# Channel attention over 16 images: a shorter table for the opening, weights loaded behind image 0, and a gram with high and low parts side by side

**Profile.** One profiled execution on the slowest core, in us unless ns is written; L12 is line 12 of the kernel. 1 busy time (PEld: TensorE's weight loads), 2 busy tenths in 40 slices (PEclk: granted clock), 3 DMA queues, 4 the chain that ended last, 5 costly groups with the idle time before them and its releaser, 6 DMA issues.

```text
span 1440.6 us, 23426 instructions
## 1 busy us (share of the span) xinstructions
PE 1368.6 (95%) x7531; PEld 1179.4 (82%) x7531; DVE 1031.8 (72%) x2239; ACT 873.8 (61%) x1385; POOL 2.2 (0%) x12
## 2 busy tenths in 40 slices
PE   4669999999999999999999999999999999999999
PEld 3557888888888888888888888888888888888887
DVE  4686777877677886777777776787767778776642
ACT  4445566765657566575665756566565657656454
POOL 0000000000000000000000000000000000000000
PEclk9778999999999999999999999999999999999999
DMA  9211445454444545344453534445354454543223
GB/s 323 93 44 66 132 133 169 140 177 130 143 159 139 168 140 170 121 150 144 157 170 119 177 118 159 147 154 176 109 166 143 132 168 140 176 131 112 79 99 128
DMA packets 109752, 205.40 MB, mean 143 GB/s; under 512 B 10032, under 2 KB 11184, under 8 KB 109616
## 3 DMA queue, kind: packets, MB, share of 16 engines
q1 hardware_dynamic: 108288, 201.37, 43.3%
q10 hardware_dynamic: 1328, 2.36, 0.5%
HBM read 103.03 MB, written 100.66 MB: 141 GB/s over the span
## 4 chain that ended last, share of the span: by engine, by line
PE 83%; DVE 9%; issue 4%; ACT 2%; DMA 1%; DVEq 0%; SPq 0%; ACTq 0%
PE main L373 16%; PE main L375 16%; PE main L374 16%; DVE pooled L827 4%; PE bank_f L417 3%; PE bank_f L485 3%; PE bank_c L373 2%; PE bank_c L375 2%; PE bank_c L374 2%; PE bank_d L373 2%; PE bank_d L375 2%; PE bank_d L374 2%; PE gram_b L375 2%; PE gram_b L374 2%; PE bank_d L485 1%
## 5 line engine op out<-in xcount | busy, mean ns | idle before, releaser
L626 ACT ACTIVATE staged<-main,small 128x512 f32<-128x512 f32 x384 | 265.2, 691 | 352.2 <-PE main L375 351.9
L373 PE MATMUL main<-x_hi,m_hi 128*128 128x512 f32 x1152 | 471.4, 409 | 2.9 <-ACT staged L626 1.5
L375 PE MATMUL main<-x_hi,m_lo 128*128 128x512 f32 x1152 | 451.4, 392 | 0.0
L374 PE MATMUL main<-x_lo,m_hi 128*128 128x512 f32 x1152 | 450.3, 391 | 0.0
L814 DVE SCALAR_TENSOR_TENSOR x_lo<-xs,small,x_hi 128x1536 fp32r<-128x1536 f32 x128 | 232.3, 1815 | 144.8 <-ACT x_hi L617 144.8
L827 DVE TENSOR_REDUCE pooled<-xs 128x384 f32<-128x1536 f32 x128 | 223.4, 1746 | 46.3 <-DMA xs<-x 38.7
L375 PEld LDWEIGHTS main<-x_hi,m_lo 128*128 128x128 f32 x1152 | 216.2, 188 | 48.0
L373 PEld LDWEIGHTS main<-x_hi,m_hi 128*128 128x128 f32 x1152 | 217.0, 188 | 44.2 <-issue 2.6
L374 PEld LDWEIGHTS main<-x_lo,m_hi 128*128 128x128 f32 x1152 | 217.2, 189 | 39.8
L617 ACT ACTIVATE x_hi<-xs,small 128x1536 fp32r<-128x1536 f32 x128 | 201.5, 1574 | 0.0
L638 ACT ACTIVATE squares<-xs,small 128x1536 bf16<-128x1536 f32 x128 | 200.9, 1569 | 0.0
(11 more groups left out here) (178 smaller groups left out, 2019.1 us busy)
## 6 DMA issues: line engine op xcount, KB each, us to landing
xs<-x SPq DMA_DIRECT2D x128, 768.0 KB, 5.5
y<-staged SPq DMA_DIRECT2D x384, 256.0 KB, 4.0
xs<-L_conv_qk_w ACTq DMA_DIRECT2D x1, 1152.0 KB, 7.6
xs<-L_conv_v_w ACTq DMA_DIRECT2D x1, 576.0 KB, 11.5
xs<-L_conv_proj_w ACTq DMA_DIRECT2D x1, 576.0 KB, 13.1
small<-L_conv_temperature SPq DMA_DIRECT2D x4, 0.4 KB, 8.8
small<-L_conv_qk_b SPq DMA_DIRECT2D x2, 1.5 KB, 7.0
small<-L_conv_v_b SPq DMA_DIRECT2D x1, 1.5 KB, 5.1
```

The source lines that it names most:

```text
L373: nc.tensor.matmul(dst, lhs[0], rhs[0], start=start, stop=False, skip_group_check=skip)
L374: nc.tensor.matmul(dst, lhs[0], rhs[1], start=False, stop=False, skip_group_check=skip)
L375: return nc.tensor.matmul(dst, lhs[1], rhs[0], start=False, stop=stop, skip_group_check=skip)
L626: nc.scalar.activation(staged[:, u % STAGES, :], main_bank[u % 3][:, :], ACT.Identity, bias=bias[:, NT * s.parity + o:NT * s.parity + o + ...
```

**Old kernel.**

| what | value |
|---|---|
| time, median of 3 | 1442.44 us (1441.19 to 1442.44) |
| profiled execution, its own time / its span | 1442.54 us / 1440.6 us |
| PE busy | 1368.6 us, 95% |
| DVE busy | 1031.8 us, 72% |
| ACT busy | 873.8 us, 61% |
| GpSimd (POOL) busy | 2.2 us, 0% |
| mean granted TensorE clock | 0.985 |
| DVE per chunk of intake, mean of one: pool L827, centre L843, low part L848 | 1.746 us, 0.420 us, 0.550 us |
| output store, issue to landing (median) | 4.0 us |

**Task.**

```python
xn = groupnorm(x, 32 groups)                      # mean and variance over 12 channels x 4096 pixels
v  = v_w @ xn + v_b                               # 384 x 4096
x_ = 2x2 mean pool of xn                          # 384 x 1024
q, k = qk_w @ x_ + qk_b
q, k = q / norm(q), k / norm(k)                   # over the 1024 pooled positions
attn = softmax(q @ k.T * temperature)             # 32 x 32 per head
y = x + proj_w @ (attn @ v) + proj_b
```

**Change tried.** It does the following. The weights are loaded on the queue of the images, behind image 0, and turned after the grams of image 0 (the key and query weights) and in the first slots behind (value and projection weights). The stage ahead of the first unit has a table of its own with 17 slots. In images 0 and 1 the transposed chunk goes to three PSUM banks in turn in place of one. High and low parts of the transposed chunk lie side by side in one tile; the gram is seven matmuls, one of 512 columns and six of 256. For the diagonal blocks 0 and 2 it leaves out low by high, and instead VectorE adds half of high by high to high by low before the scaling (the gram's consumer adds the transpose). The channel sums come from GpSimd, which adds up the pooled chunks. The staging buffers of the output are three in place of four. The score stage itself is as before.

```diff
-    STAGES = 4
+    STAGES = 3
...
-    POOL_AT = {0: 0, 3: 1, 7: 2, 9: 3, 10: 4, 14: 5, 17: 6, 20: 7}
...
+    first = Plan(slots=17, pools={0: 0, 2: 1, 3: 2, 5: 3, 7: 4, 9: 5, 11: 6, 12: 7}, shift=2,
+                 squares={4: 0, 5: 1, 6: 2, 8: 3, 9: 4, 11: 5, 12: 6, 14: 7},
+                 turns={3: 0, 4: 1, 6: 2, 8: 3, 9: 4, 11: 5, 13: 6, 14: 7},
+                 grams={4: 0, 6: 1, 8: 2, 9: 3, 11: 4, 13: 5, 14: 6, 15: 7},
+                 group=0, split_gram=1, t={2: 0, 4: 1, 6: 2}, scores={5: 0, 7: 1, 8: 2},
+                 logits=10, softmax=11, proj=13, value=15, splits={12: 0, 14: 1})
...
+        def turn_bank(s, j):
+            return main_bank[j % 3] if isinstance(s.b, int) and s.b < 2 else bank_f
...
 # SyncE: loads
             for j in range(NCH):
                 load(fixed(0), j)
+            sp.dma_start(raw_qk, qk_w.rearrange("(k p) c -> p k c", p=P)).then_inc(raw_qk_loaded, 16)
+            sp.dma_start(raw_v, v_w.rearrange("(k p) c -> p k c", p=P)).then_inc(raw_vp_loaded, 16)
+            sp.dma_start(raw_p, proj_w.rearrange("(p t) d -> p t d", t=NT)).then_inc(raw_vp_loaded, 16)
+            for j in range(NCH - 3):
+                load(fixed(1), j)
...
 # GpSimd
+            def channel_sums_of(s):
+                for j in range(NCH):
+                    pool.wait_ge(centred, NCH * s.b + j + 1)
+                    if j == 0:
+                        wait_count(pool, channel_summed, s.b)
+                        nc.gpsimd.tensor_copy(pooled_sum[:, :], pooled[:, j % 2, :]).then_inc(chunk_summed, 1)
+                    else:
+                        pool.wait_ge(chunk_summed, NCH * s.b + j)
+                        nc.gpsimd.tensor_tensor(pooled_sum[:, :], pooled_sum[:, :], pooled[:, j % 2, :], ALU.add)\
+                            .then_inc(chunk_summed, 1)
...
 # TensorE: the gram of a chunk
-                three_passes(gram_a[:, 0:CG], (h[:, 0:P], l[:, 0:P]), (h[:, 0:CG], l[:, 0:CG]), first, final)
-                three_passes(gram_b[:, 0:CG - P], (h[:, P:2 * P], l[:, P:2 * P]),
-                             (h[:, P:CG], l[:, P:CG]), first, final, skip=True)
-                three_passes(gram_b[:, CG - P:2 * CG - 3 * P], (h[:, 2 * P:3 * P], l[:, 2 * P:3 * P]),
-                             (h[:, 2 * P:CG], l[:, 2 * P:CG]), False, final, skip=True)\
-                    .then_inc(gram_done, 1)
+                h, l = xT[:, c % 2, 0:C], xT[:, c % 2, C:2 * C]
+                both = xT[:, c % 2, :].rearrange("p (v t n) -> p v t n", v=2, t=NT)
+                nc.tensor.matmul(gram_a[:, :], h[:, 0:P], xT[:, c % 2, 0:4 * P], start=first, stop=False,
+                                 skip_group_check=True)
+                nc.tensor.matmul(gram_a[:, P:C], h[:, 0:P], l[:, P:C], start=False, stop=False, skip_group_check=True)
+                nc.tensor.matmul(gram_a[:, P:C], l[:, 0:P], h[:, P:C], start=False, stop=final, skip_group_check=True)
+                three_passes(gram_b[:, 0:2 * P], (h[:, P:2 * P], l[:, P:2 * P]), (h[:, P:C], l[:, P:C]),
+                             first, False, skip=True)
+                nc.tensor.matmul(gram_b[:, 2 * P:4 * P], h[:, 2 * P:C], both[:, :, 2, :], start=False, stop=final,
+                                 skip_group_check=True).then_inc(gram_done, 1)
...
 # TensorE: the opening
             for j in range(NCH):
                 if j == 0:
                     shift(fixed(0))
-                if j == WEIGHTS_AFTER:
-                    weights()
                 turn(fixed(0), j)
                 if j >= 1:
                     gram(fixed(0), j - 1)
             gram(fixed(0), NCH - 1)
-            pe.wait_ge(w_hi_ready, NT * NT + NT)
-            for u in range(UNITS):
-                intake(fixed(1), u)
-                chain(fixed(0), u)
+            score_weights()
+            value_weights()
+            for u in range(first.slots):
...
+                intake(fixed(1), u, first)
...
+                chain(fixed(0), u, first, shared=False)
...
 # VectorE: pool, statistics and the diagonal
                 wait_count(dve, turned, NCH * s.b + j - 1)
+                wait_count(dve, chunk_summed, NCH * s.b + j - 1)
...
-                dve.wait_ge(gram_done, NCH * (s.b + 1))
-                link(nc.vector.tensor_reduce(two_sums, gram_b[:, KQ:KQ + P + 3:P + 2], AX.X, ALU.add))
+                dve.wait_ge(chunk_summed, NCH * (s.b + 1))
+                nc.vector.tensor_reduce(channel_sums, pooled_sum[:, :].rearrange("p (t n) -> p t n", t=NT), AX.X,
+                                        ALU.add).then_inc(channel_summed, 1)
...
+                dve.wait_ge(gram_done, NCH * (s.b + 1))
+                for n, bank in enumerate((gram_a, gram_b)):
+                    last = nc.vector.tensor_copy(diag[:, n, :], bank[:, 3 * P:4 * P])
+                last.then_inc(diag_ready, 1)
+                dve.wait_ge(diag_ready, 2 * s.b + 1)
+                for n, (bank, half) in enumerate(((gram_a, 0), (gram_b, 2 * P))):
+                    last = nc.vector.scalar_tensor_tensor(out=diag[:, n, :], in0=bank[:, half:half + P], scalar=0.5,
+                                                          in1=diag[:, n, :], op0=ALU.mult, op1=ALU.add)
+                last.then_inc(diag_ready, 1)
```

More of the change, by code:

```diff
@@ L70, in conv_attention_program, with __init__ @@
     ov = out.rearrange("b (p t) h w -> b p t (h w)", t=NT)
-    POOL_AT = {0: 0, 3: 1, 7: 2, 9: 3, 10: 4, 14: 5, 17: 6, 20: 7}
[L75 to L84, removed]
+    class Plan:
+        def __init__(self, slots, pools, shift, squares, turns, grams, group, split_gram, t, scores, logits, softmax,
+                     proj, value, splits):
+            self.slots, self.pools, self.shift, self.squares = slots, pools, shift, squares
+            self.turns, self.grams, self.group, self.split_gram = turns, grams, group, split_gram
+            self.t, self.scores, self.logits, self.softmax = t, scores, logits, softmax
+            self.proj, self.value, self.splits = proj, value, splits
+    steady = Plan(slots=UNITS, pools={0: 0, 3: 1, 7: 2, 9: 3, 10: 4, 14: 5, 17: 6, 20: 7}, shift=3,
+                  squares={3: 0, 7: 1, 9: 2, 12: 3, 15: 4, 17: 5, 20: 6, 22: 7},
+                  turns={5: 0, 8: 1, 9: 2, 12: 3, 14: 4, 17: 5, 20: 6, 22: 7},
+                  grams={8: 0, 10: 1, 11: 2, 14: 3, 16: 4, 19: 5, 22: 6, 23: 7},
+                  group=1, split_gram=3, t={7: 0, 9: 1, 11: 2}, scores={10: 0, 11: 1, 12: 2},
+                  logits=16, softmax=17, proj=19, value=21, splits={})
+    first = Plan(slots=17, pools={0: 0, 2: 1, 3: 2, 5: 3, 7: 4, 9: 5, 11: 6, 12: 7}, shift=2,
[4 more added lines that the diff above has]
+                 logits=10, softmax=11, proj=13, value=15, splits={12: 0, 14: 1})
     with ExitStack() as ctx:
@@ L137, in conv_attention_program @@
         neg_shift = cols(2)
+        ones_col = cols(1)
+        channel_sums = cols(NT)
         chunk_sum = cols(1)
@@ L281, in conv_attention_program, with shift_bank @@
         SMALL_LOADS = 4 + 2 + 1 + 1
-        WEIGHTS_AFTER = 2
+        def turn_bank(s, j):
+            return main_bank[j % 3] if isinstance(s.b, int) and s.b < 2 else bank_f
+        def shift_bank(s):
+            return main_bank[2] if isinstance(s.b, int) and s.b < 2 else bank_f
         block = ctx.enter_context(nc.Block())
@@ L326, in _ @@
                 sp.dma_start(bp, proj_b.rearrange("(p t) -> p t", t=NT)).then_inc(small_loaded, 16)
-            for j in range(NCH - 3):
-                load(fixed(1), j)
             sp.wait_ge(w_lo_ready, NT * NT + NT)
@@ L366, in _ @@
                                         channel_multiplier=-1).then_inc(consts_ready, 1)
+            def channel_sums_of(s):
[8 more added lines that the diff above has]
+                            .then_inc(chunk_summed, 1)
+            for b in range(B):
+                channel_sums_of(fixed(b))
         @block.tensor
@@ L397, in shift @@
                 wait_count(pe, xT_lo_ready, NCH * s.b)
-                nc.tensor.matmul(bank_f[:, 0:1], group_avg[:, :], chunk_sum, start=True, stop=True)\
+                nc.tensor.matmul(shift_bank(s)[:, 0:1], group_avg[:, :], chunk_sum, start=True, stop=True)\
                     .then_inc(shift_done, 1)
@@ L403, in turn @@
                 pe.wait_ge(centred, NCH * s.b + j + 1)
[L405 to L415, removed]
+                bank = turn_bank(s, j)
+                if bank is bank_f:
+                    n = s.b - 1
+                    if j == 3:
+                        wait_count(pe, s_read, NT * n + 2)
+                    if j == 5:
+                        wait_count(pe, rows_read, n + 1)
+                    if j == 6:
+                        wait_count(pe, p1_lo_ready, NT * n + 1)
+                    if j == 7:
+                        wait_count(pe, m_scaled, NT * n + 3)
+                    wait_count(pe, xT_lo_ready, NCH * s.b + j)
+                else:
+                    wait_count(pe, xT_lo_ready, NCH * s.b + j - 2)
```

(167 more changed lines are left out.)

57 lines of the change are left out of this document (29 added, 28 removed).

**After the run.** Run time went down by 0.63%.

| | before | after |
|---|---|---|
| time, median | 1442.03 us (10 runs, 1439.13 to 1444.56) | 1432.55 us (10 runs, 1426.65 to 1437.13) |
| ratio | | 0.9937, 95% interval 0.9927 to 0.9948 |
| profiled execution, span | 1440.6 us | 1431.9 us |
| start of the first unit | 125.9 us | 113.4 us |
| from there to the first unit of the last image (15 images) | 1262.2 us | 1266.1 us |

9.5 us (0.66%) faster, where 40 were forecast. The last two lines, from the starts of the matmuls in both timelines, say where: the opening gave 12.5 us, and the images behind it, whose gram got shorter, gave nothing and took 3.9 us.

The account below looks back on a forecast made before the run. It took TensorE to bound the images from 130 to 1345 us and a chain of VectorE work and hand-overs the opening: 1442.4 - 24 (gram) - 16 (opening) = 1402 us, range 1388 to 1420.

Parts of the forecast that it names:

- the 26 that the shorter gram was to bring: Images behind the opening: 0.23 us less a gram, over 8 chunks of 14 images, is 26 us.
- seven matmuls make a gram of 0.93 us in place of 1.16: Gram of a chunk: seven matmuls with 2048 columns at 0.45 ns a column take about 0.93 us, 0.23 less.
- Three staging buffers give a store about 10.8 us for a landing of 4.0: Output staging: with three buffers a store has about 10.8 us to land and needs 4.0.
- The share kept of the gram's gain (24 of 26 us): Images behind the opening: 24 of the gram's 26 us stay, as VectorE gains only about 2 us of work an image.
- VectorE gains 2 us of work an image: VectorE in each image: diagonal and sums add about 2 us of work to 65 of 86.5 us.
- The opening, 16 us less forecast,: Stage ahead of the first unit, a chain of VectorE work and hand-overs: 16 us less.
- Its first half: Opening up to image 1: intake of image 0 ends near 32 us, image 1 starts near 39, 10 us earlier.
- The second half: Opening from image 1 to M's low parts, 73 us: three banks and fewer slots save about 8, value weights take 2 back.
- The way to the other side: GpSimd's eight adds an image hold VectorE up, at 2.7 us each: 88 us an image, about 1455 us; slower: 0.04.

**Why the prediction was wrong: it priced the staging buffers by an average.**

The main cause of the outcome is the fourth staging buffer that the change gave up. It cost 17.4 us of the 26 that the shorter gram was to bring: with it back, the changed kernel took 1415.1 us in place of 1432.5 (the group statistics were left out of that run for room), and with three buffers and nothing left out, but each image's three stores issued ahead of one load, 1416.1 us. Taking the buffer from the kernel before cost that one 16.3 us.

**The forecast that seven matmuls make a gram of 0.93 us in place of 1.16** was right: 0.94 us by the starts in the trace, and 1.98 us less an image, summed over the eight of its 24 units behind which a gram stands.

**"Three staging buffers give a store about 10.8 us for a landing of 4.0"** is the step that failed. 10.8 us is three times the mean distance of two units and 4.0 us the median landing, but units 3 to 6 follow one another fast (2.2 to 2.3 us apart up to unit 6), and the store of unit 3 is issued 0.8 us behind the 768 KB load of a chunk on the same queue. In the trace it lands after 6.0 us; ScalarE was ready for unit 6 2.5 us earlier. ScalarE is then late with the chain's first product (weights by gram), for which VectorE waits; VectorE's next 4.6 us of work, without a gap, end with the low part of a transposed chunk, and for that TensorE waits. The interval of that turn (the transposition of a pooled chunk on TensorE) grew from 5.06 to 6.87 us. In the profiled executions TensorE waited 22.2 us in all at this place, against 6.2 us with four buffers; that is 16.0 of the 20.0 us between them from the first unit to the first of the last image (1266.1 and 1246.1). Three of the 13 waits were followed by half the clock. Their turns took 2.1 us longer than the other ten and only 0.9 of it was longer wait, so some 3.7 us of the 20.0 are the clock, by an estimate from these intervals. With the stores put ahead of that one load, still with three buffers, the store landed in 2.4 us and ScalarE's wait was gone. By the Trainium skill ("DMA: Bandwidth & Descriptors", Queues, rings and completion order) each transfer engine takes the descriptors of a ring in ring order. The two landings, 6.0 us behind the load and 2.4 us ahead of it, agree with that.

**The share kept of the gram's gain (24 of 26 us)** was too high even without the staging. With four buffers an image takes 83.95 us against 85.13, so 1.2 of 1.98 us are kept; over the 15 images it is 16.1 us (1262.2 less 1246.1 us). The rest is in three intervals that end at a turn of a chunk, 0.24, 0.41 and 0.28 us longer. At the first two TensorE waited already before the change (0.2 us and 0.3 to 0.5 us a time), at the third it comes to wait 0.3 us. The reading of the traces is that a gram ahead of such a point that ends sooner only makes the wait longer; no run took one of these hand-overs away, so that stays argued. It isn't VectorE's added work on the diagonal: in the kernel with four buffers and GpSimd's adds cut to 3 columns, cutting that to one column too left the time where it was, 1411.0 against 1411.8 us. (That VectorE gains 2 us of work an image was right: it is busy 31 us more in the 1215 us from 130 to 1345, or 2.2 us an image.)

**The opening, 16 us less forecast,** gave 12.5 us (the first unit at 113.4 in place of 125.9). Its first half, image 1 begun near 39 us and 10 us earlier, came out at 39.3, but by two misses that cancel: the intake of image 0 ended at 28.9 us, not near 32, as its second turn began 6.3 us earlier (11.7 against 18.0 us), not 3; and from there to image 1 it took 10.4 us, not 7. The second half, 6 us less from there to M's low parts by three banks, fewer slots and the value weights, gave 0.7 us (72.5 against 73.2); 1.8 us more were gained between the low parts and the first unit. Some 3 us of what is missing falls where TensorE ran at half the clock: with GpSimd's adds cut to 3 columns the first unit starts at 109.8 us, 16.1 us before that of the old kernel, and with the full ones at 113.4. The two kernels are still 0.3 us apart at 101 us and 2.9 us apart at 107.5 and 104.6 us; in between VectorE only waited, and TensorE's granted clock was 0.50 with the full sums and 1.00 with the small ones. Why the clock fell with the full sums stays open.

**The way to the other side,** GpSimd's adds holding VectorE up until VectorE sets the time (1455 us), did not come: the two engines do hold each other up, but cutting the adds to 3 columns gave 7.6 us with three buffers and 3.3 us with four. VectorE's low part of x went from 1.815 to 1.876 us in the mean, 0.5 us over the eight chunks of an image; the adds took 1.0 or 2.5 us, not 2.7 each.

In sum: 1402 forecast, plus 17.4 for the staging, plus about 8 for the part of the gram's gain that came back at the turns (24 less 16.1), plus 3.5 for the opening, makes 1431; 1432.5 was measured.

**What to carry to other kernels.**

When a change takes a buffer out of a rotation, don't price it by mean distance and median landing. Take the shortest run of uses in the timeline and the landing of the very store that must be out by then, and look at what the same queue issues just ahead of it; here a large load there made a landing of 6.0 us out of 2.4, and putting it behind the stores was worth as much as the buffer. And where the engine that is to get faster already waits at a hand-over, even 0.2 us, a part of what it saves ahead of that point may come back as a longer wait (here 0.9 us of 2.0 an image, as the traces read): ask at each such wait what the other engine's time is.

**What the runs showed of the hardware.**

GpSimd and VectorE held each other up, in both directions. GpSimd's add of 128x384 fp32 took 1.0 us for 69 chunks, and 2.5 us for the 43 where it started during VectorE's low part of x, which reads two tensors in SBUF. In the timelines of POOL and of DVE after:

```profile
637.47 1.02 POOL L369 TENSOR_TENSOR pooled_sum<-pooled_sum,pooled 128x384 f32<-128x384 f32 x1 [3.91 <-DVE pooled L872]
...
698.76 2.53 POOL L369 TENSOR_TENSOR pooled_sum<-pooled_sum,pooled 128x384 f32<-128x384 f32 x1 [7.53 <-DVE pooled L872]
```

```profile
637.77 2.34 DVE L842 SCALAR_TENSOR_TENSOR x_lo<-xs,small,x_hi 128x1536 fp32r<-128x1536 f32 x1
...
698.60 1.81 DVE L842 SCALAR_TENSOR_TENSOR x_lo<-xs,small,x_hi 128x1536 fp32r<-128x1536 f32 x1
700.33 1.51 DVE L1039 TENSOR_TENSOR work<-work,ident 128x128 f32<-128x128 f32 x3
```

Whichever starts first keeps its time: the add from 637.47 took 1.02 us and the low part behind it 2.34; the low part from 698.60 took its 1.81, the add 2.53, and the identity sums that VectorE ran at the add's end took 0.52 us each in the mean of the kernel, against 0.29 before and with the small sums. An add of 3 columns took 0.2 us in the same 69 places and 1.7 us in the 43, in which it came to an end only as VectorE's instruction did (with four buffers, small sums and the diagonal work cut, the add ran from 666.55 to 668.25 us, the low part from 666.39 to 668.20). VectorE's low part, begun during an add of 384 columns, took 2.3 us in the median in place of 1.8. The Trainium skill ("GPSIMD Engine Reference", Key points) says that GpSimd shares its SBUF interfaces with VectorE and is in contention with instructions of two SBUF inputs; the trace agrees.

A wait costs more than its length when the clock falls with it. Of the turns at which TensorE waits for VectorE after the change, ten waited 1.4 to 1.7 us and kept the clock; the three longest (2.1, 2.5 and 2.6 us) were each followed by a stretch with half of it. With the small sums and three buffers the longest was 1.9 us, and the clock stayed at 1.00. Busy time by stretch of the changed kernel (length, PE, PEld, DVE, ACT, POOL, clock, DMA), around the 2.06 us wait that ends at 646.67:

```profile
646.00:652.00 6.00, 5.33 (x27) 5.09 (x28) 3.15 (x5) 2.34 (x4) 1.00 (x1) 0.72 0.40 126
640.00:646.00 6.00, 4.61 (x25) 3.64 (x23) 4.13 (x6) 5.50 (x9) 0.00 (x0) 1.00 0.69 206
```

Matmuls of 256 columns start 0.21 us apart there, at 1.2 GHz, and 0.12 elsewhere, at 2.4. The interval of that turn took 8.2 to 8.7 us in these three images and 6.2 to 6.5 in those of the ten shorter waits.
